# Graph attention layer: signs in place of the gates' second layer, two PSUM banks for the sums, VectorE's steps reordered

**Profiler page.** The page is one execution under the profiler, slowest core; times in us unless marked ns, Lnnn a source line. Parts: engine busy times, 40 slices in busy tenths (PEclk is TensorE's granted clock), DMA queues, the critical chain, the costliest instruction groups (busy, mean ns, idle before and its releaser), DMA issues.

```text
span 4160.7 us, 172249 instructions
## 1 busy us (share of the span) xinstructions
PE 3772.6 (91%) x56059; PEld 3473.0 (83%) x56059; DVE 3873.3 (93%) x8140; ACT 3597.6 (86%) x7926; POOL 2811.5 (68%) x3344
## 2 busy tenths in 40 slices
PE   1221999999999999999999999999999999999995
PEld 1111899999999999999999999999999999999995
DVE  7998899999999999999999999999999999999998
ACT  8432899999999999999999999999999999999994
POOL 0000777777777777777777777777777777777773
PEclk9555999999999999999999999999999999999997
DMA  1030222222222222222222222222222222222232
GB/s 37 0 37 8 43 37 37 37 37 37 38 37 38 37 37 37 37 38 37 37 37 37 37 37 38 37 38 37 37 37 37 38 37 38 37 37 37 37 37 27
DMA packets 324386, 147.42 MB, mean 35 GB/s; under 512 B 187705, under 2 KB 297474, under 8 KB 324354
## 3 DMA queue, kind: packets, MB, share of 16 engines
q0 software_dynamic: 53248, 55.48, 12.4%
q1 hardware_dynamic: 270786, 91.55, 10.4%
q10 hardware_dynamic: 320, 0.00, 0.0%
HBM read 140.92 MB, written 5.33 MB: 35 GB/s over the span
## 4 chain that ended last, share of the span: by engine, by line
PE 90%; DVE 7%; ACT 2%; issue 1%; POOL 0%; DMA 0%; POOLq 0%; DVEq 0%; SPq 0%; ACTq 0%
PE ps_b L1099 13%; PE ps_a L1080 13%; PE ps_a L1082 13%; PE ps_a L1081 13%; PE ps_b L1090 7%; PE ps_b L1089 7%; PE ps_b L1088 7%; PE ps_s L1124 7%; PE ps_s L1125 5%; DVE key L675 3%; PE ps_x L1067 2%; DVE key L676 2%; PE ps_x L1069 2%; PE ps_a L1037 1%; ACT hid_lo L468 1%; ACT place_t L468 1%
## 5 line engine op out<-in xcount | busy, mean ns | idle before, releaser
L420 POOL DMA_INDIRECT rows<-node_d,idx x1664 | 1760.8, 1058 | 402.7 <-issue 296.5
L881 DVE SCALAR_TENSOR_TENSOR hid_lo<-ps_a,hid_hi 128x512 f16<-128x512 f32 x2496 | 1630.5, 683 | 43.7 <-ACT hid_hi L544 22.6
L544 ACT ACTIVATE hid_hi<-ps_a 128x512 f16<-128x512 f32 x2496 | 1390.3, 594 | 22.1 <-PE ps_a L1082 1.4
L1080 PE MATMUL ps_a<-feat,w_src 128*128 128x256 f16 x4992 | 1362.0, 273 | 1.3 <-DVE hid_lo L881 1.3
L1081 PE MATMUL ps_a<-feat,w_dst 128*128 128x256 f16 x4992 | 1361.8, 273 | 0.0
L1082 PE MATMUL ps_a<-feat,w_lo 128*128 128x256 f16 x4992 | 1361.7, 273 | 0.0
L427 POOL TENSOR_TENSOR vals<-beta,vals 128x512 f32<-128x512 f32 x832 | 870.1, 1046 | 502.1 <-DVE vals L899 494.9
L1090 PE MATMUL ps_b<-w_hi,hid_lo 128*128 128x64 f16 (+1 forms) x9984 | 925.3, 183 | 0.0
L1089 PE MATMUL ps_b<-w_lo,hid_hi 128*128 128x64 f16 (+1 forms) x9984 | 922.2, 183 | 0.0
L1088 PE MATMUL ps_b<-w_hi,hid_hi 128*128 128x64 f16 (+1 forms) x9984 | 921.5, 183 | 0.0
L1088 PEld LDWEIGHTS ps_b<-w_hi,hid_hi 128*128 128x128 f16 x9984 | 854.9, 97 | 10.8
(11 more groups left out here) (177 smaller groups left out, 6447.5 us busy)
## 6 DMA issues: line engine op xcount, KB each, us to landing
place_bc<-place_d SPq DMA_DIRECT2D x832, 64.0 KB
rows<-node_d,idx POOLq DMA_INDIRECT x1664
hblk<-hsrc_d SPq DMA_DIRECT2D x832, 32.0 KB
node_d<-node SPq DMA_DIRECT2D x1, 1625.0 KB, 21.8
hsrc_d<-node SPq DMA_DIRECT2D x2, 800.0 KB, 21.3
out_dram<-xc SPq DMA_DIRECT2D x1, 1536.0 KB
splace<-in_src_dram SPq DMA_DIRECT2D x1, 768.0 KB
sdst<-in_dst_dram SPq DMA_DIRECT2D x1, 768.0 KB
```

The costliest lines, as they stand in the source:

```text
L420: pool.indirect_dma_start(out=rows[:, u, t, :], out_offset=None, in_=node_d, in_offset=bass.IndirectOffsetOnAxis(ap=idx[:, u, t:t + 1], ax ...
L544: act.activation(hid_hi[:, s, c, :, :], ps_a[c][:, :, :], ACT.Relu).then_inc(s_hids, 1)
L881: dve.scalar_tensor_tensor(hid_lo[:, s, c, :, :].rearrange("p a g -> p (a g)"), ps_a_flat[c], 0.0, hid_hi[:, s, c, :, :].rearrange("p a g ...
L1080: pe.matmul(o, w1_src[:, 2 * c + k, :], feat[:, f, 0, :], start=True, stop=False)
```

**Starting point.**

| | value |
|---|---|
| time, median of 3 runs | 4165.14 us |
| profiled execution, its own time | 4162.41 us |
| profiled execution, its span | 4160.7 us |
| busy share TensorE / VectorE / ScalarE / GpSimd | 91% / 93% / 86% / 68% |
| chain of waits that ended last, by engine | TensorE 90%, VectorE 7%, ScalarE 2%, issue 1% |
| start of the stretch where TensorE is busy throughout | before 480 us |

**Task.**

```python
h = jnp.maximum(_layernorm(x, axis=-1), 0.0)
row, col = (edge_index[0], edge_index[1])          # src, dst
e = jnp.concatenate([x[row], x[col]], axis=-1)     # x is h here; 128 features an edge
g1 = _lrelu(jnp.einsum('ef,hgf->heg', e, gate_w1)) # 4 heads x 64
alpha = _lrelu(jnp.einsum('heg,hog->heo', g1, gate_w2))
w_edge = pos[col][None, :, None]
a = w_edge * jnp.exp(alpha)
rowsum = jax.vmap(seg)(a)                          # seg: segment sum over row
inv = 1.0 / rowsum + 1e-16
alpha_n = a * inv[:, row]
m1 = _lrelu(jnp.einsum('ef,hgf->heg', e, msg_w1))  # 4 heads x 128
beta = _lrelu(jnp.einsum('heg,hog->heo', m1, msg_w2))
out_h = jax.vmap(seg)(alpha_n * beta)
return jnp.mean(out_h, axis=0)                     # added to x
```

**Patch.** The gates' second-layer weights `w` are replaced by their signs (1, 0 or -1). The size of each, |w| of hidden unit and head, times 0.8 is multiplied into the matching row of the first layer's gate weights, since `|w| relu(v) = relu(|w| v)`. A sign is exact in fp16, so its low part is zero, and its product with the low part of the weight (`w2_lo`) is left out for the gates: two matmuls by tile and half where there were three. VectorE prepares signs and sizes between the third and the fourth phase of the sort, and TensorE's transposes of the weights wait for that. One of the three sets of scales goes.

The segment sums of even and odd groups go to two PSUM banks, and TensorE waits for the addition of the group before the last instead of the last one. In VectorE's step, the register load moves from behind the leaky ReLU's maximum to behind the first low half, and the addition of the sums from behind the comparison to the end of the step.

```diff
@@ -189,8 +194,8 @@
         ps_x = ps("ps_x", [P, 2, GROUP])
         ps_b = ps("ps_b", [P, TILES, 512])
         ps_s_bank = ps("ps_s", [P, 512])
-        ps_s = ps_s_bank[:, 0:VCOLS]
         ps_e = ps("ps_e", [P, 512])
+        ps_s = [bank[:, 0:VCOLS] for bank in (ps_s_bank, ps_e)]
 
         ps_pos = ps_s_bank[:, P:P + 64]
         ps_a_flat = [ps_a[c][:, :, :].rearrange("p a g -> p (a g)") for c in range(PAIRS)]
@@ -728,14 +734,31 @@
                 return k
 
             k = KEYS_IN
-            for s in range(1, PHASES_ROW - 1):
+            for s in range(1, 4):
+                k = row_phase(k, s)
+
+
+            dve.wait_ge(s_win, 16 * (N_WIN + HEADS))
+            gates = w2t[:, VALS:]
+            dve.tensor_scalar(gate_plus[:, :], gates, 0.0, None, ALU.is_gt)
+            dve.tensor_scalar(gate_minus[:, :], gates, 0.0, None, ALU.is_lt)
+            link(dve.tensor_scalar(gate_neg[:, :], gates, -1.0, None, ALU.mult))
+            link(dve.tensor_tensor(gate_abs[:, :], gates, gate_neg[:, :], ALU.max))
+            link(dve.tensor_reduce(gate_size[:, :], gate_abs[:, :].rearrange("p (k h) -> p k h", k=2), AX.X, ALU.add))
+            dve.tensor_tensor(gates, gate_plus[:, :], gate_minus[:, :], ALU.subtract)
+            for c in range(2):
+                last = dve.tensor_scalar(w1[:, c, :], w1[:, c, :], gate_size[:, c:c + 1], 1.0 - NEG_SLOPE,
+                                         ALU.mult, ALU.mult)
+            last.then_inc(s_wrow, 1)
+
+            for s in range(4, PHASES_ROW - 1):
                 k = row_phase(k, s)
 
 
             dve.wait_ge(s_wt, 2 + PAIRS)
             link(dve.tensor_copy(w2t[:, 0:VALS], ps_w2))
-            dve.wait_ge(s_win, 16 * (N_WIN + HEADS))
-            weight_sets = (w1[:, :, :].rearrange("p c e -> p (c e)"), w2t[:, 0:VALS], w2t[:, VALS:])
+            dve.wait_ge(s_wrow, 1)
+            weight_sets = (w1[:, :, :].rearrange("p c e -> p (c e)"), w2t[:, 0:VALS])
             for n, w in enumerate(weight_sets):
                 dve.tensor_reduce(w_low[:, n:n + 1], w, AX.X, ALU.min)
                 last = dve.tensor_reduce(w_top[:, n:n + 1], w, AX.X, ALU.max)
@@ -752,10 +775,14 @@
             link(dve.tensor_copy(w_expf[:, :], w_exp[:, :]))
             e1 = w_expf[:, 0:1]
 
+
+
             dve.tensor_scalar(power[:, 0:1], e1, -1.0, 134.0 + 127, ALU.mult, ALU.add)
-            dve.tensor_scalar(power[:, 1:3], w_expf[:, 1:3], -1.0, 128.0 + 127, ALU.mult, ALU.add)
-            link(dve.tensor_scalar(power[:, 5:7], w_expf[:, 1:3], e1, -(134.0 + 128 - 127), ALU.add, ALU.add))
-            link(dve.tensor_scalar(power[:, 3:5], power[:, 5:7], -1.0, 254.0, ALU.mult, ALU.add))
+            dve.tensor_scalar(power[:, 3:4], e1, -1.0, 134.0 + 127, ALU.mult, ALU.add)
+            dve.tensor_scalar(power[:, 1:2], w_expf[:, 1:2], -1.0, 128.0 + 127, ALU.mult, ALU.add)
+            dve.tensor_scalar(power[:, 5:6], e1, 1.0, -(134.0 - 127), ALU.mult, ALU.add)
+            link(dve.tensor_scalar(power[:, 4:5], w_expf[:, 1:2], e1, -(134.0 + 128 - 127), ALU.add, ALU.add))
+            link(dve.tensor_scalar(power[:, 2:3], power[:, 4:5], -1.0, 254.0, ALU.mult, ALU.add))
             link(dve.tensor_scalar(power[:, :], power[:, :], 23, None, ALU.logical_shift_left))
             pw = power[:, :].bitcast(F32)
             for c in range(PAIRS):
@@ -771,8 +798,9 @@
                             count[:, :].unsqueeze(2).to_broadcast([P, BLOCKS, 2])).then_inc(s_count, 1)
 
             dve.wait_ge(s_lin, 1)
-            for n, (a, b) in enumerate(((0, VALS), (VALS, VALS + HEADS))):
-                link(dve.tensor_scalar(lin[:, a:b], ps_b[:, 1, a:b], pw[:, 3 + n:4 + n], NEG_SLOPE, ALU.mult, ALU.mult))
+            for n, (a, b, slope) in enumerate(((0, VALS, NEG_SLOPE),
+                                               (VALS, VALS + HEADS, NEG_SLOPE / (1.0 - NEG_SLOPE)))):
+                link(dve.tensor_scalar(lin[:, a:b], ps_b[:, 1, a:b], pw[:, 2 + n:3 + n], slope, ALU.mult, ALU.mult))
 
             dve.wait_ge(s_total, 1)
             link(dve.tensor_scalar(grp_i[:, :], ps_s_bank[:, 0:BUCKETS], float(GROUP - 1), None, ALU.add))
@@ -791,8 +819,7 @@
             dve.tensor_scalar(iota_group[:, :], iota_group[:, :], end_col[:, 0:1], None, ALU.is_ge).then_inc(s_past, 1)
             link(dve.tensor_copy(lin_hi[:, :], lin[:, :]))
             dve.tensor_tensor(lin_lo[:, :], lin[:, :], lin_hi[:, :], ALU.subtract)
-            for n, (a, b) in enumerate(((0, VALS), (VALS, VALS + 2 * HEADS))):
-                link(dve.tensor_scalar(w2t[:, a:b], w2t[:, a:b], pw[:, 1 + n:2 + n], 1.0 - NEG_SLOPE, ALU.mult, ALU.mult))
+            link(dve.tensor_scalar(w2t[:, 0:VALS], w2t[:, 0:VALS], pw[:, 1:2], 1.0 - NEG_SLOPE, ALU.mult, ALU.mult))
             link(dve.tensor_copy(w2_hi[:, :], w2t[:, :]))
             dve.tensor_tensor(w2_lo[:, :], w2t[:, :], w2_hi[:, :], ALU.subtract).then_inc(s_wcopy, 1)
 
@@ -882,14 +909,14 @@
                                          hid_hi[:, s, c, :, :].rearrange("p a g -> p (a g)"),
                                          ALU.max, ALU.subtract).then_inc(s_hid, 1)
 
-            def add_up(g, blk):
+            def add_up(g, s, blk):
                 dve.wait_ge(s_seg, g + 1)
                 if fixed(g) and g < 1:
                     dve.wait_ge(s_clear, 1)
                 else:
                     dve.wait_ge(s_acc, g)
                 row = acc[:, bass.ds(blk, 1), :].rearrange("p b r -> p (b r)")
-                dve.tensor_tensor(row, row, ps_s[:, 0:VROW], ALU.add).then_inc(s_acc, 1)
+                dve.tensor_tensor(row, row, ps_s[s][:, 0:VROW], ALU.add).then_inc(s_acc, 1)
 
             def weights(g, s, u):
 
@@ -931,13 +958,8 @@
                 begun = not (fixed(g) and g < 1)
                 if begun:
                     leaky(g - 1, 1 - s)
-                if not (fixed(g) and g < 3):
-
-                    blk = dve.value_load(blk_row[0:1, bass.ds(g - 3, 1)], min_val=0, max_val=BLOCKS)
                 if not (fixed(g) and g + 3 >= GROUPS):
                     compare(g + 3, i + (u + 3) // SLOTS, (u + 3) % SLOTS)
-                if not (fixed(g) and g < 3):
-                    add_up(g - 3, blk)
                 if not (fixed(g) and g < 2):
                     low(g - 2, s)
                 if begun:
@@ -945,11 +967,15 @@
                 more = not (fixed(g) and g + 1 >= GROUPS)
                 if more:
                     relu_low(g + 1, 1 - s, 0)
+                if not (fixed(g) and g < 3):
+                    blk = dve.value_load(blk_row[0:1, bass.ds(g - 3, 1)], min_val=0, max_val=BLOCKS)
                 if begun:
                     weights(g - 1, 1 - s, (u - 1) % SLOTS)
                 if more:
                     relu_low(g + 1, 1 - s, 1)
                     relu_low(g + 1, 1 - s, 2)
+                if not (fixed(g) and g < 3):
+                    add_up(g - 3, 1 - s, blk)
 
             for g in range(3):
                 compare(g, 0, g)
@@ -965,16 +991,16 @@
             g = GROUPS - 1
             blks = [dve.value_load(blk_row[0:1, n:n + 1], min_val=0, max_val=BLOCKS) for n in (g - 2, g - 1, g)]
             leaky(g, 1)
-            add_up(g - 2, blks[0])
+            add_up(g - 2, 1, blks[0])
             low(g - 1, 0)
             leaving(g, 1)
             weights(g, 1, g % SLOTS)
             low(g, 1)
-            add_up(g - 1, blks[1])
-            add_up(g, blks[2])
+            add_up(g - 1, 0, blks[1])
+            add_up(g, 1, blks[2])
 
             mean = stat[:, 0, 0:1]
-            dve.tensor_scalar(mean, power[:, 5:6].bitcast(F32), 1.0 / HEADS, None, ALU.mult)
+            dve.tensor_scalar(mean, power[:, 4:5].bitcast(F32), 1.0 / HEADS, None, ALU.mult)
 
             dve.wait_ge(s_acc, GROUPS)
             sums = acc[:, 0:BLOCKS, VALS:VALS + HEADS]
@@ -1001,7 +1027,7 @@
             pe.wait_ge(s_const, N_CONST)
             pe.wait_ge(s_xin, 16 * N_XIN)
             pe.transpose(ps_pos, pos_rows[:, :], ident[0:64, 0:64]).then_inc(s_wt, 1)
-            pe.wait_ge(s_win, 16 * (N_WIN + HEADS))
+            pe.wait_ge(s_wrow, 1)
             for c in range(PAIRS):
                 for k in range(2):
                     last = pe.transpose(ps_w[c][:, k, :], w1[:, 2 * c + k, :], ident[:, :])
@@ -1102,8 +1128,10 @@
                 for t in range(TILES):
                     cols = slice(t * P, (t + 1) * P)
                     for k in range(2):
-                        split(ps_b[:, t, VALS:VALS + HEADS], hid_hi[:, s, 0, k, cols], hid_lo[:, s, 0, k, cols],
-                              (w2_hi, w2_lo), VALS + k * HEADS, VALS + (k + 1) * HEADS)
+                        w = w2_hi[:, VALS + k * HEADS:VALS + (k + 1) * HEADS]
+                        for x in (hid_hi, hid_lo):
+                            pe.matmul(ps_b[:, t, VALS:VALS + HEADS], x[:, s, 0, k, cols], w, start=False, stop=False,
+                                      skip_group_check=True)
                 for h in range(HEADS):
                     if h % 2 == 0:
```

(23 more changed lines are left out.)

**Predicted.** The prediction took TensorE to bound the loop: 4165 us, less 86 for four fewer matmuls a group, plus 3 for VectorE's losses and 1 for setup, gives 4083 us, 8 times in 10 between 4074 and 4112 us.

**Effect.** The edit cost 3.0% of the run time.

The changed kernel takes 4288.76 us (median of 4 runs, 4288.07 to 4289.94) against 4165.18 us (4 runs) before: a ratio of 1.0297, 95% interval 1.0279 to 1.0315. It is 3% slower, 124 us.

The account below looks back on a forecast made before the run.

Parts of the forecast that it names:

- TensorE is the bound and busy throughout: Loop over 832 groups: TensorE busy 1000.00 us from 2000 to 3000 us, 4.433 us a group, against VectorE's 940.47 us.
- Four of twelve gate matmuls fall away: Gates' second layer on TensorE: twelve matmuls take 0.31 us; four fewer give back 0.103 us a group, 86 us in all.
- VectorE follows: VectorE in the loop: work stays 4.17 us in a 4.33 us period; 0 to 0.02 us a group lost, some 3 us.
- VectorE's waits for ScalarE: Before low halves and leaky ReLU: 2.4 us each in 300 us, 0.07 us a group together, shrinking when VectorE runs late.
- its hole stays what it was: Moved register load on VectorE: behind a 0.68 us low half instead of a 0.70 us maximum, hole still 0.10 us a group.
- The second bank and the late addition cut no wait that TensorE has: Sums' PSUM banks and the addition moved to the step's end: claimed to cut no present TensorE wait; no time counted.
- The setup grows by about 1 us: Ahead of the loop: VectorE gets about ten operations of 0.15 us, some replacing others, 1 us more.
- The slower case: Loop: VectorE becomes bound, moved load adds a 0.23 us hole, 4.50 us a group, 4221 us; slower had chance 0.03.

**Why the prediction was wrong.**

The main cause: the register load that gives the address of the sums was moved into a ring of dependences that goes round once a group and sets its period. The ring is: weights on VectorE, product on GpSimd, the product's high parts on ScalarE, the copies of the features on ScalarE, first high half of the hidden layer on ScalarE, first low half on VectorE, weights of the next group. It leaves TensorE out. Before the change it could go round in 4.385 us, and TensorE with 4.441 us a group was just slower. The load behind the first low half takes the start of the weights from 0.605 to 0.811 us after that half's start, and the ring to 4.590 us. (4.590 - 4.441) x 832 groups = 124 us, which is what was measured (4288.76 against 4165.18 us). The changed kernel with only that load put back into its old place, behind the leaky ReLU's maximum, took 4113.45 us. The kernel before with only the order of VectorE's step and the banks changed took 4285.06 us.

Point by point:

- *TensorE is the bound and busy throughout.* True of the kernel before, and no wait of TensorE stood in the profile there. What this couldn't tell is how near the next bound was: 4.385 us, 0.056 us a group away.
- *Four of twelve gate matmuls fall away, 0.103 us a group, 86 us, all on TensorE's path.* The size was right on TensorE: eight matmuls hold it for 0.204 us a group where twelve held it for 0.305 us. That all of it comes off the time was wrong. With the signs alone the kernel took 4113.72 us against 4164.08, 50 us faster. After the first (4.441 - 4.385) x 832 = 47 us the ring takes over as the bound, and the rest of the matmuls' time becomes idle time of TensorE. This missed by some 36 us; it didn't turn the sign.
- *VectorE follows: 4.17 us of work, a hole at the load as long as before, 0 to 0.02 us a group lost, some 3 us.* This is the step that failed. The load's hole was priced as a share of VectorE's time, and judged by whether VectorE has room. VectorE had room, and was busy for only 910 of 1000 us after the change. What counts is what waits for the operation behind the load. In the old place that was the comparison for the group three ahead, which TensorE takes up a step later; in the new one the weights, for which GpSimd waits at once. So 0.206 us went into the ring, 0.149 us more than TensorE's old period left room for, and that is 124 us in 832 groups. With the load one place further down, behind the second low half, the kernel took 4113.37 us, with a hole of about 0.2 us on VectorE all the same: the same load, on the same engine, at no cost. VectorE's waits for ScalarE did not shrink either, as was counted on: those before the low halves grew from 2.4 to 19.3 us in 300 us.
- *The load stands behind an operation of about 0.7 us in both places, so its hole stays what it was, 0.10 us a group.* The length did stay, but 0.10 us was too small a reading of it. In the kernel before, the comparison started 0.85 us after the maximum ahead of the load, against 0.61 us where no load stands between them: a hole of 0.24 us a group. In the new place it is 0.206 us. The 7.1 us of waits from which the 0.10 us were taken are only the part of the holes that shows as idle time: the maximum is drawn 0.70 us long, though the next operation can start after 0.61 us. The change thus gave VectorE no new hole; it moved one of 0.2 us from where nobody waited into the ring. There the low half ahead of it has just waited for ScalarE, the load's read starts 0.1 us after that half, and its 0.8 us till the weights start outlast the 0.605 us after which they could. The Trainium skill, page "Perfetto Trace Analysis", section "Sequencer-only Instruction (DRAIN, etc)", says that where the sequencer executes an instruction itself, it fetches the next one only after that one has had its semaphores and has executed; the trace agrees, with the load's parts of 0.30, 0.19 and 0.02 us one behind the other and the weights' start 0.14 us after the last of them began.
- *The second bank and the late addition cut no wait that TensorE has.* Right: with both of them, the signs and the load in its old place the kernel took 4113.45 us, with the signs and neither of them 4113.72 us. The late addition even looks guilty in the trace, as TensorE waits 0.33 us a group for the maximum behind it; with the load alone put back that wait fell to 3.1 us in 300.
- *The setup grows by about 1 us.* Too small to matter: TensorE's first linear matmul of the loop starts at 421.1 us before and 421.2 us after.
- *The slower case: 4221 us, if the load leaves a new hole of 0.23 us and VectorE becomes the bound.* The load was the culprit and the size of its hole (0.206 us) was near; its way to the time was another. It adds in full to a ring of 4.385 us, not to VectorE's work and waits of 4.27 us, and so the outcome is 68 us above that case.

**What to carry to other kernels.**

Before a bound's work is cut, look for the next one among the rings, not among the busy shares: follow one group from an operation through everything that waits for it back to the same operation of the next group, and add the steps from start to start. Here that sum was 4.385 us against 4.441 us, so only about 50 us of 86 were to be had, and beyond that slack every 0.1 us put between two of its operations costs 83 us in 832 groups. Then ask of a hole on an engine who waits for the operation behind it. A register load that held VectorE up by 0.2 us a group cost nothing ahead of the comparison and ahead of the third low half, and 175 us ahead of the weights.

**What the runs showed of the hardware.**

- A register load from on-chip memory on VectorE occupies its sequencer for 0.30 us of read, 0.19 us of register operations and 0.02 us of assertion. In the changed kernel 0.05 us of register operations stand ahead of the read as well, probably for the index. When the load stood behind an operation that had just waited, the next one started 0.811 us after that operation instead of 0.605 us; without the operations ahead of the read it was 0.721 us.
- VectorE's sequencer took up the load only once the input of the operation ahead of it was there. In 2000 to 2300 us the read started, after the end of ScalarE's operation that makes this input, 0.16 us later on average in the kernel before, 0.13 us in the changed one and 0.20 us in the changed one with the load put back behind the maximum, and in none of their 203 loads less than 0.12 us later. The load hid where VectorE was still at earlier operations then. With the load put back the read started 0.39 us before the maximum ahead of it, and the next operation lost 0.02 us. In the kernel before the load stood in the same place, but in 61 of 68 groups the maximum had already started, and the next operation lost 0.24 us.
- TensorE's busy time hid its idle time. In the kernel before with only the order of VectorE's step and the banks changed it reads 998.69 of 1000 us, though a group took 4.588 us and its matmuls were the same 67 that had fit into 4.441 us, so about 3% was idle. A matmul of 256 columns is drawn 0.27 us long and the next follows after 0.11 us, so gaps up to the difference don't show: one pair of neighbours in that kernel starts at 2101.99 and 2102.32 us, 0.33 us apart, and only 0.06 us of it lie between the drawn matmuls. The period of a group, matmuls counted over the stretch, tells it.
- The Trainium skill, page "Perfetto Trace Analysis", section "DVE / Act Engine Instruction (TENSOR_ADD, Activation, etc)", says that a reported duration runs to the acknowledged write. The trace agrees in so far as the low half is reported with 0.69 us and the weights can start 0.605 us after it started; sums over a ring are therefore taken from start to start, not from durations.
